# Two batches at the end of a transformer block: another order of their last stages on three engines

### Which function is being tuned?

```python
# first block, its end
nx2 = _ln(x, ln2_g, ln2_b) * (1 + sc_f[:, None, :]) + sh_f[:, None, :]
ffn = jax.nn.silu(nx2 @ ffn_w1) * (nx2 @ ffn_w3) @ ffn_w2
return x + g_f[:, None, :] * ffn
...
# second block
xn = layer_norm(x, norm_g, norm_b)
q = (xn @ Wq + bq).reshape(B, T, H, dh)
k = (xn @ Wk + bk).reshape(B, T, H, dh)
v = (xn @ Wv + bv).reshape(B, T, H, dh)
q = jax.nn.softmax(q, axis=-1)
k = jax.nn.softmax(k, axis=1)
ctx = jnp.einsum('bnhd,bnhl->bhdl', k, v)
y = jnp.einsum('bnhd,bhdl->bnhl', q, ctx).reshape(B, T, D)
...
h = layer_norm(y, sn_g, sn_b) * (1.0 + scale) + shift
h = jax.nn.silu(h) @ out_W + out_b
return x + gate_msa * h
```

### Which lines change?

No instruction is new and none changes its operands. On TensorE, VectorE and ScalarE the calls from the second batch's feed-forward on stand in another order, and four groups of `keep_warm` (4, 8, 6 and 32 products) are gone; the groups of 16 and 18 stay. The second batch's feed-forward is completed before the first batch's `kqv`, and after it the two batches alternate stage by stage. Both `last_product` stand at the end, behind both `xT4`. GpSimd's list and that of the DMA queue are as before.

```diff
--- before.py
+++ after.py
@@ -646,21 +646,21 @@
             nx2(1)
             h_tanh(1, 0)
             h_tanh(1, 1)
-            nx3(0)
             h_tanh(1, 2)
             h_tanh(1, 3)
+            nx3(0)
             k_exp(0)
             v_copy(0)
+            k_copy(0)
+            nx3(1)
             q_exp(0)
-            k_copy(0)
-            q_copy(0)
-            nx3(1)
             k_exp(1)
             v_copy(1)
+            q_copy(0)
+            k_copy(1)
             q_exp(1)
-            k_copy(1)
+            q_copy(1)
             h4(0)
-            q_copy(1)
             h4(1)
 
 
@@ -982,23 +982,23 @@
             xh3(0)
             ffn(1, 2)
             ffn(1, 3)
+            x2(1)
             k_max(0)
+            xh3(1)
             q_max(0)
-            x2(1)
             context(0)
-            xh3(1)
+            k_max(1)
+            q_max(1)
             q_sums(0)
             stats4(0)
-            k_max(1)
-            xh4(0)
-            q_max(1)
-            silu4(0)
             context(1)
             q_sums(1)
+            xh4(0)
             stats4(1)
-            result(0)
+            silu4(0)
             xh4(1)
             silu4(1)
+            result(0)
             result(1)
 
 
@@ -1425,33 +1425,29 @@
             keep_warm(7, 8)
             h_products(1, 0)
             h_products(1, 1)
-            keep_warm(7, 4)
+            h_products(1, 2)
             ffn_out(1, 0)
+            h_products(1, 3)
+            ffn_out(1, 1)
             xT3(0)
-            h_products(1, 2)
-            h_products(1, 3)
-            kqv(0)
-            ffn_out(1, 1)
-            k_back(0)
             ffn_out(1, 2)
             ffn_out(1, 3)
+            kqv(0)
+            k_back(0)
+            xT3(1)
+            context(0)
+            kqv(1)
             q_back(0)
-            context(0)
-            keep_warm(5, 8)
+            k_back(1)
             linear_out(0)
-            xT3(1)
-            keep_warm(5, 6)
-            kqv(1)
-            k_back(1)
-            xT4(0)
-            keep_warm(5, 16)
             q_back(1)
             context(1)
-            last_product(0)
             linear_out(1)
-            keep_warm(5, 32)
+            keep_warm(5, 16)
+            xT4(0)
             xT4(1)
             keep_warm(5, 18)
+            last_product(0)
             last_product(1)
```

### Where does the old version spend its time?

How to read it: one execution, slowest core, us unless ns; L and a number is a source line. 1 busy time by engine, 2 the same in 40 slices (tenths; PEclk the granted TensorE clock), 3 DMA queues, 4 the chain that set the end, 5 groups by cost and what they waited for, 6 DMA issues and landing times.

```text
span 304.3 us, 7112 instructions
## 1 busy us (share of the span) xinstructions
PE 286.2 (94%) x2783; PEld 151.2 (50%) x2783; DVE 235.3 (77%) x527; ACT 195.5 (64%) x375; POOL 96.1 (32%) x148
## 2 busy tenths in 40 slices
PE   8789998989999999999989999999998899998984
PEld 4456754523433434434424434434446767577773
DVE  3766696889899999899899899895306699666572
ACT  1585345878898898898888898889682421341401
POOL 4134111028777031051461962285000101203110
PEclk9999999999999999999999999999999999999998
DMA  7896954901101210110110110100000000000011
GB/s 247 209 301 200 367 177 136 280 4 56 56 25 32 57 52 5 56 54 3 56 53 3 56 55 10 48 4 0 3 0 2 0 3 0 0 3 0 0 37 36
DMA packets 17949, 20.41 MB, mean 67 GB/s; under 512 B 1942, under 2 KB 16858, under 8 KB 17502
## 3 DMA queue, kind: packets, MB, share of 16 engines
q1 hardware_dynamic: 17916, 19.96, 22.0%
HBM read 10.84 MB, written 6.82 MB: 58 GB/s over the span
## 4 chain that ended last, share of the span: by engine, by line
PE 69%; DVE 12%; ACT 8%; SPq 4%; issue 2%; DMA 2%; POOL 1%; POOLq 0%; ACTq 0%; DVEq 0%
PE ps L1159 20%; PE ps L1112 14%; PE ps L1135 6%; PE ps L1063 5%; ACT parts L555 3%; PE ps L1172 3%; SPq L269 3%; PE ps L1121 3%; PE ps L1144 2%; PE ps L1315 2%; PE ps L1250 2%; PE ps L1012 2%; DVE mneg L734 2%; DMA stk<-mrow 2%; PE ps L1046 2%
## 5 line engine op out<-in xcount | busy, mean ns | idle before, releaser
L734 DVE TENSOR_REDUCE mneg<-ps 128x1 f32<-128x512 f32 x256 | 159.8, 679 | 19.6 <-PE ps L1121 16.9
L555 ACT ACTIVATE parts<-ps 128x512 f32<-128x512 f32 x256 | 137.5, 592 | 27.5 <-PE ps L1144 15.0
L1135 PE MATMUL ps<-stk 63*128 63x512 bf16 x256 | 87.2, 384 | 1.2 <-ACT kv L535 0.7
L1112 PE MATMUL ps<-stk 60*128 60x512 bf16 x256 | 83.8, 383 | 3.4 <-DMA stk<-mrow 1.5
L1159 PE MATMUL ps<-parts,vb 128*32 128x256 f32 x1024 | 81.0, 391 | 0.2 <-ACT oev L546 0.2
L1112 PEld LDWEIGHTS ps<-stk 60*128 60x128 bf16 x256 | 21.1, 93 | 57.3 <-issue 27.2
L1144 PE MATMUL ps<-cb 64*128 64x128 bf16 x256 | 33.4, 215 | 0.0
L348 POOL CAST mprt<-mneg 128x16 bf16<-128x16 f32 x16 | 3.4, 213 | 92.5 <-DVE mneg L734 69.0
L1121 PE MATMUL ps<-cb 64*128 64x128 bf16 x256 | 32.1, 215 | 0.0
L1159 PEld LDWEIGHTS ps<-parts,vb 128*32 128x32 f32 x1024 | 20.6, 108 | 21.8 <-issue 9.7
L1135 PEld LDWEIGHTS ps<-stk 63*128 63x128 bf16 x256 | 22.4, 93 | 9.0 <-ACT parts L555 4.9
(11 more groups left out here) (162 smaller groups left out, 366.8 us busy)
## 6 DMA issues: line engine op xcount, KB each, us to landing
kv<-kv SPq DMA_DIRECT2D x2, 896.0 KB
stk<-qk_gk SPq DMA_DIRECT2D x16, 96.0 KB, 2.3
stk<-qk_gq SPq DMA_DIRECT2D x16, 96.0 KB, 2.3
stk<-qk_sk SPq DMA_DIRECT2D x16, 96.0 KB, 2.2
stk<-qk_sq SPq DMA_DIRECT2D x16, 96.0 KB, 2.3
stk<-mrow SPq DMA_DIRECT2D x64, 3.0 KB
wc<-pk_c SPq DMA_DIRECT2D x1, 1024.0 KB, 6.1
qk_gk<-parts SPq DMA_DIRECT2D x2, 384.0 KB, 3.8
```

Source lines behind the costliest of these rows:

```text
L555: act.activation(a_buf[:, (4 * n + kt) % A_BUFS, h, :], bank(st_bank(n, kt, pos)), ACT.Exp) \
L734: dve.tensor_reduce(mneg[:, step % 2, r:r + 1], bank(s_bank(step, r)), AX.X, ALU.max, negate=True) \
L1112: ins = pe.matmul(dst, stk[at:at + MROW, u, 1, pair, P * q:P * (q + 1)], stk[at:at + MROW, u, 0, pair, :], start=True, stop=u % 2 == 1)
L1135: ins = pe.matmul(bank(st_bank(step, kt, pos)), stk[at:at + MROW + PARTS, u, 0, pair, P * kt:P * (kt + 1)], stk[at:at + MROW + PARTS, u, 1 ...
```

### How fast was the old version?

| what | us |
|---|---|
| time before, median of 3 runs (lowest, highest) | 307.31 (307.1, 308.54) |
| the profiled execution's own time | 306.07 |
| its span in the profile | 304.3 |
| PE (TensorE) busy in the span | 286.2 (94%) |
| DVE (VectorE) busy | 235.3 (77%) |
| ACT (ScalarE) busy | 195.5 (64%) |
| POOL (GpSimd) busy | 96.1 (32%) |

### Faster or slower?

The kernel now needs 1.2% less time.

The changed kernel takes 302.85 us as a median against 307.21 for the kernel before, a ratio of 0.9876 with a 95% interval of 0.9837 to 0.9914 (the ratio is worked out over the runs; the quotient of the two medians is 0.9858). The profiled execution's span is 300.0 us, against 304.3. Executions of one kernel differ with their mean granted TensorE clock: the four of the changed kernel took 301.32, 302.20 (the profiled one), 303.49 and 303.79 us at 0.994, 0.993, 0.989 and 0.989, and of 25 later ones of the kernel before, the ten at 0.996 or more have a median of 305.49 us and the fourteen at 0.992 or less one of 307.25.

A forecast was written before the change was run, and what follows sets the result against it. The end was taken as set by the second batch's chain of small VectorE, ScalarE and GpSimd steps, each waiting for the one before. Net 3.4 us earlier, less about 0.5 for stores; forecast 304.7 us, range 303.2 to 307.4.

The forecast's parts named there:

- The start of the last chain: Second batch's feed-forward sum at the kernel's end: ready near 270.1 us instead of 274.93, 4.8 us earlier.
- list of what leaves this stretch: Before the second batch's sum: first batch's key, query, value product, key transposes, some four fillers, a short wait; 4.8 us.
- The tail: From the second batch's sum to its last result: 27.3 us instead of 26.0, both batches sharing VectorE to the end.
- The fall of the clock: After TensorE's 2.8 us gap between the last two transposes: clock may fall to 1.2 GHz, doubling eighteen fillers and last products.
- the strongest way to the other side: The clock falls to 1.2 GHz after the gap between the last transposes: 309 us; slower given 0.07.
- a shorter fall: A briefer clock fall around the last fillers and products, costing about 1 us.
- The stores: At the kernel's end: four stores bunched together give back about 0.5 us.

### Why was the prediction right, and where some of its terms missed?

**The main cause.** The kernel got faster because the second batch's feed-forward sum, which starts the chain that ends last, is complete 11.18 us after the batch's first hidden product instead of 15.99, and because the new order behind it, in which the two batches take turns stage by stage, lets the second batch use that lead. Neither half does it alone. With the feed-forward put first and the rest in the old order, 1.39 of the 4.81 us were left at the last result: the second batch's normalisation stood behind the first batch's context product on VectorE, which waited 2.41 us for it, and its transposes behind the first batch's output product on TensorE. With the turns alone, the feed-forward in its old place and the clock kept at full speed by fillers (TensorE products that nothing reads), 0.44 us were gained up to the last result. With both and the clock kept at full speed, the time from the first hidden product to the last result is 11.18 + 25.68 = 36.86 us against 42.01, a gain of 5.15; the changed kernel as it stands, in which the clock fell, has 3.50 of it. Dropping the four groups of fillers alone made the old kernel no faster (ratio 1.0032, interval 0.9999 to 1.0066).

**The start of the last chain: right.** The prediction added the sixteen hidden products, four accumulations and one set of transposes from the durations of before and put the sum near 270.1 us. It started at 270.07. The gain of 4.8 us there was forecast and measured as 4.81 from the first hidden product. The prediction's list of what leaves this stretch comes to only about 4.4 us by the trace of before. The rest is about the half microsecond by which the first batch's transposes between the products are shorter: they ran 1.10 us behind a short wait before and 0.60 after.

**The tail: the total right by luck, its make-up wrong.** The tail is the time from that sum to the end of the second batch's last result. The prediction put it at 27.3 us instead of 26.0, on account of the work that the first batch now does beside it, with the clock at full speed. The trace shows 27.33, but by two errors that cancel. With 22 fillers put into TensorE's gap between the last two sets of transposes the clock stayed up and the tail took 25.68 us: taking turns lengthens nothing. What made it 27.33 is the fall of the clock, 1.65 us.

**The fall of the clock: foreseen, but left out of the sum and mis-priced.** The prediction saw a gap of 2.8 us between the last two sets of transposes; it was 2.73. It named a fall to 1.2 GHz and a time of 309 us, some 4.3 more than its forecast, as the strongest way to the other side, and about 1 us for a shorter fall. The fall came in the profiled execution: the granted clock was 0.52 from 292 to 294 us and 0.63 from 294 to 296. It cost 1.65 us, between the two prices. The eighteen fillers behind the gap took 3.35 us instead of 2.13, and the sixteen steps of the last products 2.42 instead of 1.95, as the clock was back at 1.00 from 296 on. The Trainium skill, "TensorE: Matmul & The Clock Gate", section "What's actually happening", has an idle TensorE at 1.2 GHz and a busy one at 2.4. The trace agrees in part: the clock fell to about half behind the gap and stayed at 1.00 where fillers kept TensorE busy, but in the gap itself (288 to 290 us) it was still 1.00. The same page, section "Loop structure matters more than you think", says that "whether your matmuls stay warm is determined by your loop nest"; here the same products ran at full clock or at about half by what stood ahead of them, and the tail took 25.68 or 27.33 us.

**The stores: the wrong sign.** The prediction added 0.5 us for four stores close together, a price that no row showed. The time from the last result to the end of the span fell instead, from 3.35 to 2.60 us. It is 2.55 to 2.62 in each kernel that ends with four results in a row and 3.24 to 3.35 in each that gives the first batch's results some 6 us earlier. The view of the output tensor shows the landing times, before and then after:

```profile
DMA to landing us min/median/max: 1.9/1.9/2.8
```

```profile
DMA to landing us min/median/max: 1.9/2.0/2.0
```

One store of before took 2.8 us to land. None of after did. The transfers by queue during the last stores (packets, MB, share of the DMA engines' time), before (two stores) from 299 to 304.3 us and then after (four stores) from 295 to 300, hold one packet of an instruction queue (q14) before and none after:

```profile
q1 hardware_dynamic: 544, 0.26, 17.9%
q14 instruction: 1, 0.01, 0.4%
```

```profile
q1 hardware_dynamic: 1088, 0.52, 37.3%
```

Such a packet stands among the last two stores in each of the three kernels with a late store (2.7 to 2.9 us) and in none of the four without. In the trace of before the stores move 263 GB/s from 302.0 to 302.5 us, and then a few last packets trickle on at 20 and 9 GB/s up to 303.5. So four stores close together cost nothing, and the late store goes with the instruction packet. As packet and order of the stores come together in all seven kernels, that the packet delays the store is likely but not shown.

**The time.** 304.7 us was named, 2.6 less than 307.31. The prediction's own terms, 3.4 less 0.5, would give 304.4; it does not say what the other 0.3 is for. The ratio gives 0.9876 * 307.31 = 303.5 us (302.3 to 304.7 by its interval), inside the range of 303.2 to 307.4 and near its lower end; the median of the runs, 302.85, lies 0.35 us below that end. In the two traces the gain is 3.5 us up to the last result (4.81 - 1.31), where 3.4 had been forecast, and 0.75 at the stores, where 0.5 had been taken off. So the term that left the forecast too small is chiefly that of the stores; the two errors in the tail cancel.

### What carries over to other kernels?

Ask of a reorder not only when the last chain starts, but behind whose waits each of its steps stands in every engine's list: the earlier start here was worth 1.39 us until the next steps were moved too, and then 5.15 with the clock held. Price the gaps that a new order opens on TensorE together with what runs right after them: fillers that stood in front of the last products held them up once the clock had fallen, and fillers put into the gap itself gave 1.65 us back. Whether leaving out the eighteen fillers in front of the last products would have done as well was not tried. An experiment that opens such a gap mixes two causes; hold the clock with fillers before its time is read.

### What did the runs show of the hardware?

The clock did not fall inside the gap of the changed kernel. The stretch from 290 to 292 us, in which TensorE works again from 290.44 on, still shows 1.00, and the next one 0.52: the low clock met the work behind the gap. With the longer gap of 3.92 us in the kernel that takes turns but keeps the second batch's feed-forward in its old place, the stretch that holds the gap's end (278 to 280 us) was already at 0.77, and the next one at 0.50. The stores were the other surprise: four of 128 KB issued within 2 us landed in 1.9 to 2.0 us each, where the two pairs of before took 1.9 to 2.8, with one packet of an instruction queue among the second pair.
